# Four engines' step orders rearranged in a two-layer transformer written with orders by hand

## The chip, the cores and the metric

The kernel runs on one core of a Trainium2 chip. The metric is the time of one execution on the device in microseconds. TensorE is called PE here, VectorE DVE, ScalarE ACT, GpSimd POOL and SyncE SP, as in the profile.

## The reference

Eight sequences ("batches") of 256 tokens with 128 features pass through two layers, post-normed. What matters, cut from the reference:

```python
# layer 0: attention, 16 query heads over 4 key/value heads, rotary positions
q, k, v = rope(x @ Wq), rope(x @ Wk), x @ Wv
x = layernorm(x + softmax(q @ k.T * SCALE) @ v @ Wo + bo)
# layer 0: linear layer on activations rounded to a 6-bit grid, blocks of 32
qx, s = mx_quantize(x)          # scale = blockwise max |x| / 7.5
x = layernorm(x + (qx * s) @ quantized(W).T + b)
# layer 1: local attention in segments of 64, global one over segment means
x = layernorm(x + local_attention(x) + global_attention(segment_means(x)))
# layer 1: mixture of 8 experts, each token to the expert of the largest logit
g, e = top1(softmax(x @ Wr + br))
out = layernorm(x + g * (relu(x @ W1[e] + b1[e]) @ W2[e] + b2[e]))
```

All of it is float32, with products of split high and low parts where the rounding matters.

## The kernel before

**Stages.** A batch goes through three turns. In a turn the engines do, interleaved, layer 0's projections of the newest batch, layer 0's attention and quantised layer of the batch one back, and layer 1 of the batch two back. Turns 0, 1 and 2 are written out, turns 3 to 7 are a hardware loop, and a tail takes the last two batches to the end (`sweep`, L555).

**Orders by hand.** Each compute engine has a string of steps for a turn and one for the tail (L114 to L178). A step is `kind.number`, with one mark for the batch one back and two for two back, as in `S.5'`. An engine does its steps strictly in the order of its string; each step waits on semaphores for what it reads and for the room that it writes. So the strings alone set the order of the work, and a step that waits holds all that stand behind it on its engine.

**Layer 0's steps.** PE: `X` (transpose of the batch), `Q.0` to `Q.7`, `K`, `V` (projections), `S` (scores of a pair of heads), `Peven`, `Podd` (transposes of the probabilities), `O` (times V), `f_Wo`, `f_xdT` and `f_F` (the quantised layer). DVE: `qrt`, `krt` (rotary products), `max`, `rsums`, `f_stats`, `f_norm`, `f_quant`. ACT: `exp`, `PTeven`, `PTodd`, `oT`. POOL: `qrope`, `norm` (probabilities divided by their sums, L710), `f_z`, `f_xd`, and the reciprocal roots of `f_stats` (L678). S.c needs qrope.c and the free bank of pair c-2, which exp clears; exp needs max; norm needs rsums, which needs exp; Peven needs norm.

**Layer 1's steps.** `t_x2T` transposes what f_norm.1 of DVE wrote (L791 from `xa`, L1430); then the local and global attention (`t_QK`, `t_V`, `t_kL`, `t_vL`, `t_SL`, `t_Gp`, `t_SG`, `t_PL`, `t_OL`, `t_Y3`), the norm (`t_stats.2`, `t_norm.2`), the logits (`t_x3T`, `t_LG`) and the route (`t_route`, `t_pos`, `t_slot`). For batches 0 to 6 POOL scatters the rows by expert into a buffer in HBM (`t_scatter`, two indirect DMAs). ACT first fills that buffer with empty rows (`empty`, eight DMAs, L1259, once). The setup of the weights are the steps `w` (once, with the first batch). `brows` (once, in POOL) sets w1 and wq to zero, when they are no longer needed, for the biases that SP loads there.

**The tail.** In the tail the last batch goes through layer 1, and then all eight experts densely: `t_1hot`, `t_up.e`, `t_down.e`, `t_moe`, `t_stats.3`, `t_norm.3` and the store. The scattered rows of the other seven are fetched as 11 pairs of blocks of 128 rows by SP (L642), each block with the number of its expert in a register, and go through `z_T` (transpose, L1030), `z_hi`, `z_lo` (ACT and DVE, split in two parts), `z_up` (L1048 to L1051), `z_relu`, `z_hT` (L1060), `z_hTs`, `z_down` (L1072, L1074), `z_stats`, `z_rstd`, `z_norm` and `z_out` (POOL, two indirect stores, L748). z_up.0 waits for the biases and for the last batch's exp; z_T.c waits for z_lo.c-1, z_up.c for z_relu.c-2, z_hT.c for z_relu.c.

In the loop DVE's cast of `t_slot` stands at L1613, f_norm.1 of DVE at L1430, qrt at L1457 and max at L1465. f_norm and f_stats have steps of the same name in POOL: those add the bias to the normed rows, and take the reciprocal root. `sweep`, which reads the strings:

```python
for i in ... : turn(newest=i, one_back=i - 1, two_back=i - 2)   # turns 0 to 7, 3 on in a loop
for kind, c, back in steps(tail):
    step(B - back, kind, c)
```

Of the kernel before, what the change touches and what calls it, by code (L numbers as in the profile page):

```python
# [111 lines left out]


PE_ORDER = """  # L114
    Q.5' w.0' Peven.1' O.0' S.3' Podd.1' w.1' f_xdT.0'' Q.6' w.2' f_F.0'' Peven.2' Q.7' S.4' Podd.2' O.1' X.0 w.3'
    w.4' t_x2T.0'' Peven.3' S.5' Podd.3' t_QK.0'' w.5' w.6' K.0 Peven.4' O.2' t_V.0'' S.6' Podd.4' O.3' w.7'
    t_SL.1'' t_SL.0'' O.4' Peven.5' t_Gp.0'' S.7' t_SG.0'' Podd.5' w.8' w.9' t_PL.0'' O.5' t_OL.0'' Peven.6' K.1
    t_oLT.0'' Podd.6' t_Y3.0'' Peven.7' Q.0 O.6' Q.1 t_x3T.0'' Podd.7' S.0 O.7' t_LG.0'' V.0 Q.2 f_Wo.0' f_Wo.1' S.1
    Q.3 t_pos.0'' Peven.0 Q.4 S.2 Podd.0
"""  # L120
PE_TAIL = """
    Q.5' O.0' Peven.1' S.3' Podd.1' f_xdT.0'' Q.6' f_F.0'' O.1' Peven.2' Q.7' Podd.2' S.4' t_x2T.0'' Peven.3'
    t_QK.0'' Podd.3' O.2' S.5' t_V.0'' t_SL.1'' t_SL.0'' Peven.4' t_Gp.0'' S.6' t_SG.0'' Podd.4' t_PL.0'' O.3'
    t_OL.0'' Peven.5' t_oLT.0'' S.7' Podd.5' t_Y3.0'' O.4' Peven.6' O.5' Podd.6' t_x3T.0'' Peven.7' t_LG.0'' Podd.7'
    O.6' t_pos.0'' O.7' f_Wo.0' f_Wo.1' z_T.0' f_xdT.0' f_F.0' z_T.1' z_up.0' z_T.2' t_x2T.0' t_QK.0' z_up.1' t_V.0'
    t_SL.1' t_SL.0' z_T.3' t_Gp.0' t_SG.0' z_hT.0' t_PL.0' z_up.2' t_OL.0' z_hT.1' t_oLT.0' z_T.4' z_down.0' z_T.5'
    t_Y3.0' z_up.3' z_hT.2' z_down.1' z_down.2' z_hT.3' t_x3T.0' z_up.4' z_T.6' t_LG.0' z_up.5' t_1hot.0' z_hT.4'
    z_T.7' z_down.3' z_up.6' z_hT.5' z_T.8' t_up.0' z_down.4' z_T.9' z_up.7' z_hT.6' t_up.1' t_down.0' z_down.5'
    z_down.6' z_T.10' z_up.8' z_hT.7' z_up.9' z_down.7' z_hT.8' t_up.2' t_down.1' t_up.3' z_hT.9' z_up.10' z_down.8'
# [13 lines left out]
    t_expL.0'' PTeven.4' PTodd.4' t_expG.0'' t_pLT.0'' t_pLT1.0'' exp.12' exp.13' t_oLTsb.0'' t_oGT.0'' oT.3'
    PTeven.5' PTodd.5' exp.14' exp.15' oT.4' PTeven.6' PTodd.6' t_x3Tsb.0'' oT.5' PTeven.7' t_lexp.0'' PTodd.7'
    oT.6' empty.0' oT.7' f_xdTsb.0' z_hi.0' z_hi.1' z_hi.2' t_x2Tsb.0' t_qL.0' z_relu.0' t_expL.1' t_expL.0'
    z_relu.1' t_expG.0' z_hTs.0' t_pLT.0' t_pLT1.0' z_hi.3' t_oLTsb.0' z_hi.4' t_oGT.0' z_relu.2' z_hTs.1' z_hTs.2'
    z_relu.3' t_x3Tsb.0' t_x3hi.0' z_hi.5' z_hTs.3' z_hi.6' t_lexp.0' z_relu.4' z_relu.5' z_hTs.4' z_hi.7'
# [4 lines left out]
    qrt.7' max.8' max.9' f_norm.1'' t_means.0'' rsums.4' xTlo.0 max.10' max.11' w.0' rsums.5' krt.0 t_kL.0'' w.1'
    max.12' t_vL.0'' max.13' t_sL.1'' t_sL.0'' t_G.0'' w.2' t_sG.0'' rsums.6' max.14' max.15' w.3' t_softG.0''
    t_oL.0'' rsums.7' krt.1 t_stats.2'' qrt.0 w.4' w.5' w.6' t_norm.2'' qrt.1 max.0 max.1 t_route.0'' t_route.1''
    w.7' rsums.0 w.8' w.9' qrt.2 f_stats.0' max.2 max.3 qrt.3 f_norm.0' f_quant.0' rsums.1 qrt.4 max.4 max.5
# [3 lines left out]
    qrt.7' f_norm.1'' max.8' max.9' t_means.0'' t_kL.0'' max.10' max.11' rsums.4' t_vL.0'' t_sL.1'' t_sL.0''
    rsums.5' t_G.0'' t_sG.0'' max.12' max.13' t_softG.0'' t_oL.0'' rsums.6' max.14' max.15' t_stats.2'' rsums.7'  # L160
    t_norm.2'' t_route.0'' t_route.1'' t_slot.0'' z_table.0' f_stats.0' f_norm.0' f_quant.0' f_quant.1' f_quant.2'
    z_lo.0' f_stats.1' z_lo.1' f_norm.1' t_means.0' z_lo.2' t_kL.0' t_vL.0' t_sL.1' t_sL.0' t_G.0' t_sG.0'
# [11 lines left out]
    f_norm.1'' qrope.6' qrope.7' norm.4' norm.5' norm.6' t_stats.2'' norm.7' t_scatter.0'' f_res.0' f_stats.0'
    f_norm.0' f_z.0' f_xd.0' f_stats.1' f_norm.1' t_stats.2' z_rstd.0' z_rstd.1' z_out.0' z_out.1' z_rstd.2'
    z_rstd.3' z_out.2' z_out.3' z_rstd.4' z_rstd.5' z_rstd.6' z_out.4' z_rstd.7' z_out.5' z_out.6' z_rstd.8'
    z_out.7' z_rstd.9' z_out.8' z_rstd.10' z_out.9' z_out.10' t_stats.3'
# [1526 lines left out]
```

## Time and profile before

| what | value |
|---|---|
| median of three runs | 585.82 us (581.4 to 586.93) |
| the profiled execution | 587.34 us, span 585.0 us |
| mean granted clock of PE | 0.939 |
| busy: PE, DVE, ACT, POOL | 474.0, 390.8, 303.7, 273.8 us |

The span is the time between the first and the last instruction of the profiled execution; the execution has 2.3 us around it. Busy times of engines overlap, so none of them is a time by itself.

### The profile page before, as it was taken

The page shows a single profiled execution, that of the slowest core. Times are in us where ns is not written, and L with a number is a line of the kernel's source. Part 1 is how long each engine was busy: PE and PEld are TensorE (multiplying, and loading weights), DVE is VectorE, ACT ScalarE, POOL GpSimd, SP SyncE. Part 2 cuts the span into 40 slices and gives each one's busy share as a digit, 9 for nine tenths or more (in the row PEclk, how much of TensorE's full clock was granted, in tenths as well). Part 3 has the DMA queues.
Part 4 walks back from the last instruction along what each step waited for, and adds up shares of the span by engine and source line. Part 5 has one row for each costly group of instructions (what it writes and reads, how often), then busy time and mean ns, then how long its engine had stood idle before and what let it go on. Part 6 is the DMA issues. An engine that isn't in the chain of part 4 may idle for free.

```text
span 585.0 us, 11886 instructions
## 1 busy us (share of the span) xinstructions
PE 474.0 (81%) x3563; PEld 353.7 (60%) x3563; DVE 390.8 (67%) x1123; ACT 303.7 (52%) x913; POOL 273.8 (47%) x276
## 2 busy tenths in 40 slices
...
DMA packets 31279, 19.24 MB, mean 33 GB/s; under 512 B 3093, under 2 KB 29758, under 8 KB 31244
## 3 DMA queue, kind: packets, MB, share of 16 engines
...
q8 instruction: 17, 0.28, 0.2%
...
## 4 chain that ended last, share of the span: by engine, by line
issue 28%; DVE 24%; PE 21%; POOL 14%; ACT 5%; ACTq 4%; DMA 1%; DVEq 1%; SPq 0%; POOLq 0%
POOL probs L710 5%; PE pS L867 5%; DVE negmax L1465 5%; ACTq L1259 4%; ACT probs L1190 3%; PE pF L910 3%; PE pP L881 3%; DVE qrt L1457 3%; POOL out L748 2%; PE pO L895 2%; DVE xa L1430 2%; POOL xb L685 2%; POOL krope L699 1%; POOL rstd L678 1%; POOL zrstd L744 1%
## 5 line engine op out<-in xcount | busy, mean ns | idle before, releaser
L710 POOL TENSOR_TENSOR probs<-probs,rsums 128x1024 f32<-128x1024 f32 x64 | 121.1, 1893 | 150.9 <-DVE rsums L1472 148.5
L1190 ACT ACTIVATE probs<-pS,negmax 128x256 f32<-128x256 f32 x256 | 117.4, 471 | 79.0 <-DVE negmax L1465 53.5
L1198 ACT ACTIVATE probsT<-pP 128x512 f32<-128x512 f32 x128 | 76.9, 601 | 81.6 <-PE pP L881 79.8
L867 PE MATMUL pS<-kd,qrope 64*128 64x256 f32 x512 | 78.5, 428 | 25.9 <-ACT probs L1190 25.6
L1465 DVE TENSOR_REDUCE negmax<-pS 128x2 f32<-128x512 f32 x128 | 82.7, 683 | 19.3 <-PE pS L867 19.1
L881 PE MATMUL pP<-cst,probs 128*128 128x128 f32 x512 | 83.8, 288 | 7.4 <-POOL probs L710 3.7
L881 PEld LDWEIGHTS pP<-cst,probs 128*128 128x128 f32 x512 | 56.6, 144 | 31.9 <-issue 27.0
L895 PE MATMUL pO<-probsT,V 128*64 128x256 f32 x512 | 72.6, 406 | 0.8 <-ACT oT L1204 0.6
L867 PEld LDWEIGHTS pS<-kd,qrope 64*128 64x128 f32 x512 | 46.9, 197 | 42.6 <-ACT probs L1190 29.9
L705 POOL TENSOR_TENSOR qrope<-qrt 128x256 f32<-128x256 f32 x64 | 47.3, 744 | 19.4 <-DVE qrt L1457 17.7
L796 PE MATMUL pQ<-xT_hi,wq_hi 128*128 128x256 f32 x128 | 43.0, 336 | 13.3 <-DVE qrt L1457 12.5
L1190 ACT ACTIVATION_READ_ACCUMULATOR probs<-pS,negmax 128x1 f32 x256 | 52.1, 204 | 0.0
L895 PEld LDWEIGHTS pO<-probsT,V 128*64 128x64 f32 x512 | 33.5, 141 | 24.9 <-issue 11.5
L1472 DVE RECIPROCAL rsums<-psums 128x4 f32<-128x4 f32 x64 | 11.2, 175 | 55.7 <-ACT probs L1190 53.5
L1457 DVE TENSOR_TENSOR qrt<-pQ,cst 128x512 f32<-128x512 f32 x64 | 43.8, 685 | 6.0 <-PE pQ L798 5.7
L678 POOL TENSOR_TENSOR rstd<-var,epow 128x2 f32<-128x2 f32 x25 | 17.6, 706 | 62.4 <-DVE var L1412 62.4
L796 PEld LDWEIGHTS pQ<-xT_hi,wq_hi 128*128 128x128 f32 x128 | 25.2, 197 | 24.6 <-DVE qrt L1457 21.5
L797 PE MATMUL pQ<-xT_lo,wq_hi 128*128 128x256 f32 x128 | 37.1, 290 | 0.0
L798 PE MATMUL pQ<-xT_hi,wq_lo 128*128 128x256 f32 x128 | 36.9, 288 | 0.0
L1204 ACT ACTIVATE oT<-pO 128x256 f32<-128x256 f32 x64 | 24.7, 385 | 18.7 <-PE pO L895 18.7
L910 PE MATMUL pF<-wo,oT 128*128 128x128 f32 x256 | 30.7, 279 | 0.5 <-ACT oT L1204 0.5
L910 PEld LDWEIGHTS pF<-wo,oT 128*128 128x128 f32 x256 | 30.0, 196 | 1.3 <-ACT oT L1204 1.3
...
## 6 DMA issues: line engine op xcount, KB each, us to landing
...
```

The lines of the kernel that those rows point to most:

```text
L705: g.tensor_tensor(qrope[:, c % 2, :], qrt[:, c % 2, 0:N], qrt[:, c % 2, N:2 * N], ALU.add).then_inc(qrope_ready, 1)
L710: g.tensor_tensor(probs[:, c % 2], probs[:, c % 2], rsums[:, c % 2, :].unsqueeze(2).to_broadcast([P, 2 * TT, N]), ALU.mult).then_inc(probs ...
L796: mm(o, a_hi, b_hi, start=True, stop=False)
L797: mm(o, a_hi, b_lo, start=False, stop=False)
L867: last = mm(pS[:, h, t * N:(t + 1) * N], qrope[rows, c % 2, t * P:(t + 1) * P], kd[rows, kv, :], start=True, stop=True)
L881: last = tr(pP[:, kt * N + t * P:kt * N + (t + 1) * P], probs[:, c % 2, h * TT + t, kt * P:(kt + 1) * P], ident)
L895: last = mm(pO[h * DH:(h + 1) * DH, 0:N], V[:, kt, kv * DH:(kv + 1) * DH], probsT[:, c % 2, h, kt * N:(kt + 1) * N], start=(kt == 0), stop ...
L910: last = mm(pF[:, c * D:(c + 1) * D], oT[:, p, c * P:(c + 1) * P], wo[:, p, :], start=(p == 0), stop=(p == PAIRS - 1))
L1190: s.activation(probs[:, pair % 2, k, :], pS[:, h, t * N:(t + 1) * N], ACT.Exp, bias=negmax[:, pair % 2, k:k + 1], accum_out=psums[:, pair ...
L1198: s.activation(probsT[:, c % 2, h, :], pP[:], ACT.Copy).then_inc((pTeven_ready, pTodd_ready)[h], 1)
L1457: v.tensor_tensor(qrt[:, c % 2, :], pQ[:].rearrange("p a c -> p (a c)"), cossin, ALU.mult).then_inc(qrt_ready, 1)
L1465: v.tensor_reduce(negmax[:, pair % 2, h * TT:(h + 1) * TT], pS[:, h, :].rearrange("p (t k) -> p t k", k=N), AX.X, ALU.max, negate=True).th ...
```

## The change

Only the eight strings change; no step is added, dropped or rewritten, and the code that reads the strings is the same. In the loop the cut between two turns moves (S.2 and Podd.0 of PE, and their like on the other engines, now open the next turn, which by itself changes no order). Beside that:

- PE: X.0 and t_x2T change places around O.1 and Peven.3, K.0 goes to after Podd.5, Podd.7 ahead of Q.1, t_pos ahead of Q.3, and the one-time steps w lie elsewhere.
- ACT: `empty` goes from ahead of exp.0 of batch 1 to behind PTeven.0 of batch 1; t_x2Tsb, t_qL, t_expL, t_lexp and xT move by one to three steps.
- DVE: f_norm.1 goes from behind to ahead of max.8 and max.9, qrt.7 from ahead of them to behind; t_kL, t_vL, rsums.5, rsums.6, krt.0, qrt.2, rsums.0, t_route.1 and w move.
- POOL: norm.4, qrope.6 and norm.5 stand around t_scatter, qrope.7 behind norm.5; qrope.2 goes ahead of f_stats.0, qrope.3 from there to after norm.1; brows from between qrope.0 and qrope.1 to between norm.6 and f_norm.1.
- The tails: PE takes z_up.0, z_T.1 and z_T.2 ahead of f_xdT and z_hT.0, z_up.1 and z_up.2 ahead of t_x2T, and most of the sorted work ahead of t_up.0; the other engines' z steps follow. DVE has z_lo.0 between f_quant.0 and f_quant.1 and the z_stats and z_norm of more pairs ahead of t_norm.2 and t_route.1.

The core of the diff:

```diff
 PE_TAIL (from f_Wo.1 on)
-z_T.0' f_xdT.0' f_F.0' z_T.1' z_up.0' z_T.2' t_x2T.0' t_QK.0' z_up.1' t_V.0'
-t_SL.1' t_SL.0' z_T.3' t_Gp.0' t_SG.0' z_hT.0' t_PL.0' z_up.2' t_OL.0' z_hT.1' t_oLT.0' z_T.4' z_down.0' z_T.5'
-t_Y3.0' z_up.3' z_hT.2' z_down.1' z_down.2' z_hT.3' t_x3T.0' z_up.4' z_T.6' t_LG.0' z_up.5' t_1hot.0' z_hT.4'
...
-z_hT.10' z_down.9' t_down.2' t_up.4' t_down.3' z_down.10' t_up.5' t_down.4' t_up.6' t_down.5' t_up.7' t_down.6'
-t_down.7' t_moe.0'
+z_T.0' z_up.0' z_T.1' z_T.2' f_xdT.0' z_hT.0' f_F.0' z_up.1' z_up.2'
+t_x2T.0' z_hT.1' z_T.3' t_QK.0' z_down.0' z_hT.2' z_T.4' t_V.0' t_SL.1' t_SL.0' z_up.3' t_Gp.0' z_T.5' z_down.1'
+t_SG.0' z_hT.3' z_T.6' z_up.4' t_PL.0' z_down.2' t_OL.0' z_up.5' z_T.7' t_oLT.0' z_down.3' t_Y3.0' z_hT.4'
+z_up.6' z_hT.5' z_T.8' z_up.7' z_down.4' z_T.9' z_up.8' t_x3T.0' z_down.5' t_LG.0' z_hT.6' z_up.9' z_T.10'
+z_hT.7' z_down.6' t_1hot.0' z_hT.8' z_down.7' z_up.10' t_up.0' z_hT.9' z_down.8' t_up.1' t_down.0' t_up.2'
+t_down.1' z_hT.10' z_down.9' z_down.10' t_up.3' t_down.2' t_up.4' t_down.3' t_up.5' t_down.4' t_up.6' t_down.5'
+t_up.7' t_down.6' t_down.7' t_moe.0'
 DVE_TAIL (from t_slot on)
-z_table.0' f_stats.0' f_norm.0' f_quant.0' f_quant.1' f_quant.2' z_lo.0' f_stats.1' z_lo.1' f_norm.1' t_means.0' z_lo.2'
...
-t_softG.0' t_oL.0' z_lo.3' z_lo.4' z_stats.0' t_stats.2' t_norm.2' z_norm.0' z_stats.1' z_lo.5' z_norm.1'
-t_x3lo.0' t_route.0' t_route.1'
+z_table.0' f_stats.0' f_norm.0' f_quant.0' z_lo.0' f_quant.1' f_quant.2' z_lo.1' z_lo.2' f_stats.1' f_norm.1'
...
+t_G.0' z_lo.5' t_sG.0' t_softG.0' z_norm.0' z_stats.1' z_norm.1' t_oL.0' z_lo.6' z_stats.2' z_norm.2' t_stats.2'
+z_lo.7' z_stats.3' z_lo.8' z_lo.9' t_norm.2' z_norm.3' z_stats.4' t_x3lo.0' t_route.0' z_norm.4' z_stats.5'
+t_route.1'
 DVE_ORDER
-qrt.7' max.8' max.9' f_norm.1'' t_means.0'' rsums.4' xTlo.0 max.10' max.11' w.0' rsums.5' krt.0 t_kL.0''
+max.8' max.9' qrt.7' rsums.4' xTlo.0 max.10' max.11' w.0' t_means.0'' t_kL.0'' rsums.5'
...
+qrt.6 f_stats.1' rsums.3 t_slot.0'' f_norm.1'
 ACT_ORDER
-oT.7' t_lexp.0'' w.9' empty.0' exp.0 exp.1
+empty.0'' PTodd.0' exp.4' exp.5'
...
+oT.7' w.9' exp.0 t_lexp.0'' exp.1 Vsb.0 exp.2 exp.3 PTeven.0
 POOL_ORDER
-norm.4' qrope.6' qrope.7' norm.5' norm.6' f_norm.1'' w.0' f_res.0' norm.7' krope.0 t_stats.2'' qrope.0 brows.0''
-qrope.1 norm.0 f_stats.0' qrope.2 qrope.3 f_norm.0' f_z.0' norm.1 qrope.4 f_xd.0' norm.2 qrope.5 f_stats.1'
-norm.3 t_scatter.0''
+qrope.7' norm.6' brows.0'' f_norm.1'' w.0' f_res.0' norm.7' krope.0 t_stats.2'' qrope.0 qrope.1 norm.0 qrope.2
+f_stats.0' f_norm.0' f_z.0' norm.1 qrope.3 qrope.4 f_xd.0' norm.2 qrope.5 f_stats.1' norm.3 norm.4 qrope.6
+t_scatter.0'' norm.5
 PE_ORDER (around S.5)
-Q.7' S.4' Podd.2' O.1' X.0 w.3' w.4' t_x2T.0'' Peven.3' S.5' Podd.3' t_QK.0'' w.5' w.6' K.0 Peven.4'
+Q.7' w.3' S.4' Podd.2' w.4' t_x2T.0'' w.5' O.1' Peven.3' X.0 S.5' Podd.3' w.6' w.7' t_QK.0'' Peven.4'
```

## Rows read from the trace of the kernel before

**Rows 1.** The page, section 1: busy time, share of the span, instructions.

```profile
PE 474.0 (81%) x3563; PEld 353.7 (60%) x3563; DVE 390.8 (67%) x1123; ACT 303.7 (52%) x913; POOL 273.8 (47%) x276
```

**Rows 2.** Windows: us, busy time of each engine, PE's granted clock, DMA.

```profile
235.50:269.50 34.00, 33.21 (x286) 25.07 (x284) 22.40 (x61) 23.02 (x68) 16.02 (x14) 1.00 0.03 10
269.50:291.50 22.00, 16.89 (x121) 11.91 (x120) 19.83 (x54) 11.78 (x41) 14.04 (x15) 1.00 0.01 3
242.90:300.00 57.10, 51.20 (x401) 37.81 (x400) 42.32 (x116) 34.45 (x106) 29.65 (x28) 0.97 0.02 7
300.00:355.50 55.50, 49.57 (x401) 36.68 (x400) 42.18 (x116) 34.34 (x106) 29.65 (x28) 1.00 0.02 7
291.20:294.60 3.40, 3.40 (x17) 2.37 (x15) 2.17 (x6) 1.57 (x6) 2.18 (x3) 0.57 0.06 20
499.40:513.10 13.70, 6.31 (x22) 4.90 (x23) 7.67 (x27) 1.81 (x5) 3.26 (x5) 0.52 0.25 59
530.00:578.30 48.30, 43.81 (x315) 38.55 (x313) 30.17 (x155) 17.09 (x36) 28.48 (x32) 1.00 0.07 20
```

**Rows 3.** Timeline of PE in a loop turn: start, us, and idle before.

```profile
288.95 0.44 PE L813 MATMUL pQ<-cst,x_in 128*128 128x128 f32 x2 [0.97 <-DVE qrt L1457]
290.66 0.44 PE L791 MATMUL pT<-cst,xa 128*128 128x128 f32 x2 [1.27 <-DVE xa L1430]
```

**Rows 4.** Timeline of PE in the tail, around batch 7's quantised layer.

```profile
498.72 0.44 PE L1030 MATMUL pQ<-cst,probs 128*128 128x128 f32 x2 [2.64 <-DMA probs<-rows_by_expert]
505.20 0.69 PE L791 MATMUL pF<-cst,xd 128*128 128x128 f32 x2 [6.04 <-POOL xd L760]
...
511.15 0.64 PE L791 MATMUL pT<-cst,xa 128*128 128x128 f32 x2
```

**Rows 5.** Timeline of DVE in the tail, first step of f_quant.1.

```profile
501.07 0.29 DVE L1319 TENSOR_SCALAR pw<-z 128x256 uint32<-128x256 uint32 x1 [0.80 <-POOL z L755]
```

**Rows 6.** Timeline of PE in the tail: a z_up's first, its follower, a z_hT.

```profile
513.64 0.47 PE L1048 MATMUL pS<-w,first_rows 128*128 x1
...
514.93 1.09 PE L938 MATMUL pT<-wT,aT 128*64 128x128 f32 x16
...
531.30 0.60 PE L1060 MATMUL pP<-cst,probsT 128*128 128x128 f32 x4
```

**Rows 7.** Waits of PE from 511.6 to 578.3: total, times, longest.

```profile
PE pS L1048 <- issue: 3.3, 12, 0.5
PE pT L965 <- DVE vG L1532: 1.2, 1, 1.2
```

**Rows 8.** Timeline of DVE at the start of the tail.

```profile
469.27 1.64 DVE L1532 TENSOR_TENSOR vG<-vG,cst 16x128 f32<-16x128 f32 x1
```

**Rows 9.** Timeline of DVE in a loop turn, and the cast in the tail.

```profile
286.60 1.71 DVE L1613 CAST slot<-row_no 128x2 int32<-128x2 f32 x1
...
288.82 1.27 DVE L1465 TENSOR_REDUCE negmax<-pS 128x2 f32<-128x512 f32 x2
290.01 0.59 DVE L1430 TENSOR_SCALAR xa<-y,mean,rstd 128x128 f32<-128x128 f32 x2
...
489.96 0.17 DVE L1613 CAST slot<-row_no 128x2 int32<-128x2 f32 x1
```

**Rows 10.** Timeline of POOL in the same loop turn.

```profile
286.39 1.89 POOL L710 TENSOR_TENSOR probs<-probs,rsums 128x1024 f32<-128x1024 f32 x1
```

**Rows 11.** Timeline of ACT and of PE around the eight transfers of `empty`.

```profile
69.27 25.16 ACTq L1259 DMA_DIRECT2D rows_by_expert<-empty  x8
...
96.52 2.08 PE L867 MATMUL pS<-kd,qrope 64*128 64x256 f32 x8 [22.06 <-ACT probs L1190]
```

**Rows 12.** Groups of POOL by line: busy us, mean ns of one, idle before.

```profile
L723 POOL MEMSET w<- 128x2048 f32 x1 | 1.8, 1809 | 0.0
```

**Rows 13.** Timeline of POOL, norm.7 of batch 1.

```profile
138.49 1.89 POOL L710 TENSOR_TENSOR probs<-probs,rsums 128x1024 f32<-128x1024 f32 x1 [0.84 <-DVE rsums L1472]
```

**Rows 14.** Timeline of POOL in the tail, one store of a z_out.

```profile
572.66 1.04 POOL L748 DMA_INDIRECT out<-kd  x1 [0.19 <-issue]
```

More of the change, by code:

```diff
@@ L114 @@
 PE_ORDER = """
[L115 to L119, printed above, removed]
+    S.2' Podd.0' w.0' w.1' Q.5' Peven.1' O.0' S.3' Podd.1' f_xdT.0'' Q.6' f_F.0'' Peven.2' w.2' Q.7' w.3' S.4'
@@ L120 @@
+    Podd.2' w.4' t_x2T.0'' w.5' O.1' Peven.3' X.0 S.5' Podd.3' w.6' w.7' t_QK.0'' Peven.4' O.2' t_V.0'' S.6' Podd.4'
+    O.3' w.8' t_SL.1'' t_SL.0'' O.4' Peven.5' t_Gp.0'' S.7' t_SG.0'' Podd.5' K.0 t_PL.0'' O.5' t_OL.0'' Peven.6' K.1
+    t_oLT.0'' Podd.6' t_Y3.0'' Peven.7' Q.0 O.6' Podd.7' Q.1 t_x3T.0'' S.0 O.7' t_LG.0'' w.9' V.0 Q.2 f_Wo.0'
+    f_Wo.1' S.1 t_pos.0'' Q.3 Peven.0 Q.4
 """
 PE_TAIL = """
[L122 removed]
```

68 lines of the change are left out of this document (33 added, 35 removed).

## The prediction

> **How I read the profile.** The busy shares come first [rows 1]: PE is busy for 474.0 of 585.0 us and no engine more, so the run is bound by turns, and only a reading by stage says what a reordering is worth.
>
> The windows give the stages [rows 2]. A turn of the loop takes 57.1 us (242.9 to 300.0) or 55.5 us (300.0 to 355.5), one after the other. Two parts make it up. From the step S.5 to the end of f_Wo.1 (235.5 to 269.5) PE is busy for 33.21 of 34.0 us: PE is the bound. From there to the next S.5 (269.5 to 291.5) DVE is busy for 19.83 of 22.0 us and PE for 16.89: DVE's strict order is the bound. PE's two longest waits there are 0.97 us of X.0 for qrt.7 and 1.27 us of t_x2T for f_norm.1, and S.5 begins right behind [rows 3].
>
> The 1.6 us between a long and a short turn are the clock: from 291.2 to 294.6 PE is granted 0.57 of full speed on average, nearly all of it the lower level of 1.2 GHz, while before, from 235.5 on, it has 1.00 [rows 2]. Ahead of the fall lie those two waits, but the turns without a fall have them too. Such a fall comes in every second turn, four times ahead of the tail.
>
> The tail (from 444 on) is where PE's order changes most. After f_Wo.1 PE waits 2.64 us for the first sorted rows, does z_T.0, then nothing for 6.04 us, until POOL has made xd, the last of batch 7's quantising [rows 4]. From 499.4 to 513.1 it is busy for 6.31 of 13.7 us at 0.52 of its clock; from 530.0 to 578.3 it is busy for 43.81 of 48.3 us at full clock [rows 2]. So the tail has one hole, some 13 us long, and behind it TensorE is nearly the bound up to t_down.7. The forecast rests on that reading.
>
> **Tail, the sorted blocks taken up earlier.** Today z_up.0 stands behind f_xdT and f_F, and z_T.1 and z_T.2 too. Changed, z_T.0, z_up.0, z_T.1 and z_T.2 stand ahead of f_xdT; z_hT.0, z_up.1 and z_up.2 lie between f_xdT and t_x2T. z_up.0 needs z_hi.0 and z_lo.0; z_lo.0 now lies in DVE between f_quant.0 and f_quant.1, where DVE waits 0.80 us for POOL's z anyway [rows 5], so f_xdT comes no later. Before t_x2T (511.15 now [rows 4]) three pieces more are then done: z_up.1, z_up.2 and z_hT.0. A z_up takes 1.29 us (513.64 to 514.93) and a z_hT 0.60 [rows 6]; a z_up also has an issue gap of 3.3 us in 12, 0.28 us, in it [rows 7]. Together 2 x 1.57 + 0.60 = 3.7 us leave the part in which PE is the bound: **-3.7**. If PE were not the bound there, this would be 0; 43.81 of 48.3 us busy speaks for nearly all of it.
>
> With PE at work through the hole, some of its low clock goes: the work from 511.15 to 513.1 ran at half speed, 1 us lost; I take half of it back, **-0.5** (0 to -3, if the clock stays high through the hole). z_T.2 no longer stands right ahead of t_x2T, **-0.4**, its length at that clock. Further on, batch 7's attention has waits of PE of its own, the longest 1.2 us for vG, which the z steps now stand in front of [rows 7]: **-1.0** (0 to -2.6 with the shorter ones). The tail's sum is -5.6.
>
> The last steps have more pairs t_up, t_down behind z_down.10 and fewer ahead, with no more work in all; what follows t_down.7 (moeT, the norm, the store) stays. POOL's sorted output starts earlier along with its blocks, so it isn't the end.
>
> **Tail, its first part (444 to 496).** Q.7 stands behind t_x2T, which costs t_x2T nothing and S.4 less. vG took 1.64 us at 469.27, the longest of its kind, held there while POOL was in a norm [rows 8]; norm.5, norm.4 and qrope.6 now lie elsewhere in POOL's order. I take **-1.0** (-1.6 to +0.6, a Q step late).
>
> **Loop, f_norm.1 ahead of max.8, qrt.7 behind max.9.** By lengths alone t_x2T could run 1.9 us earlier: max.8 and max.9 took 1.27 us and stood ahead of f_norm.1's 0.59 with qrt.7 [rows 9]. But DVE's cast in t_slot took 1.71 us from 286.60, where the same form took 0.17 in the tail [rows 9]: it ended as POOL's norm.3 did, 286.39 plus 1.89 [rows 10]. f_norm.1, put right behind it, begins at 288.2 to 288.3, as qrt.7 does today. max.9 then ends at 288.2 + 0.6 + 1.2 = 290.0 against 290.09, and exp.8, exp.9 and S.5 stay where they are. X.0 and t_x2T were never the last that S.5 waits for; their idle time merges into one piece. **0 per turn** (+0.4 to -0.4; six turns, 2.4 us either way).
>
> The Trainium skill, page "SBUF — State Buffer", section "Who interferes with whom", has a rule that speaks against this edit: VectorE and GpSimd share a port pair under an exclusive lock, and copies, casts and tensor_scalar in a two-port mode can be blocked for the whole of a GpSimd instruction. By it f_norm.1, a tensor_scalar, would stand still until norm.3 ends, as the cast did; the trace agrees, 1.71 against 0.17 us. Without the rule the sum would have up to 1.9 us a turn more in it.
>
> K.0, Podd.7 and t_pos change places inside PE's unbroken part, t_kL, t_vL and rsums.6 where DVE waits for PE, qrope.2 and qrope.3 by a POOL step of about 0.7 us, qrope.7 still ends well before S.7: nothing, each covered by the work of that part; without the cover each costs its length, in the 2.4 us above. The w steps run once, during turn 1's loading.
>
> **Start.** ACT issues eight transfers that empty the sorted rows, 25.16 us from 69.27; PE waits 22.06 us with S.1 behind them [rows 11]. Changed, exp.0 to exp.3, Vsb and PTeven.0 of batch 1 stand ahead, and then the eight, behind which all the same comes to a stop, as nothing else makes exp.4. The stall is moved, not covered; what DVE and POOL can do beneath it (batch 0's f_ steps) is what it gains. **-1.0** (-3 to +1).
>
> brows in POOL sets w1 to zero in 1.81 us and wq, half as long, in about 1 [rows 12], 2.8 us, now ahead of norm.7 in turn 2, which waited 0.84 us [rows 13]. **+1.0** once (0 to +2).
>
> **Clock in the loop.** Four falls of 1.6 us: -6.4 if all go; +4.8 if three more turns get one. One longer wait of PE in place of two speaks for more, the rest of the order for no change: **0**.
>
> **Sum.** -5.6 - 1.0 + 0 - 1.0 + 1.0 + 0 = -6.6 us. The profiled execution took 587.34 us (span 585.0), which would become 580.7; the median of the three runs is 585.82, 581.4 to 586.93, and on it the forecast is 579.2, said as 579. A difference within 1%, 5.9 us, is about what can't be told from none here.
>
> **Rivals.**
> 1. Faster: the four falls go as well, 579.2 - 6.4 = 572.8. For it: the waits ahead of them change shape. Against: turns with the same waits have no fall. Chance 0.14.
> 2. No change: the tail's filling only lengthens other waits. z_stats.3, z_lo.8 and z_lo.9 stand in DVE ahead of t_norm.2, so that t_x3T and the routing come some 8 us later by my walk through the orders; if PE then lacks sorted work, the 5.6 us are lost: 584.8. Chance 0.13.
> 3. Slower: z_norm.4 stands in DVE ahead of t_route.1. It waits for z_rstd.4 in POOL, that for z_out.1, and a z_out is two stores of about 1 us each with gaps (1.04 us for one) [rows 14]. t_1hot waits for t_route.1, all experts for t_1hot. By my walk t_1hot comes at 549 and PE has sorted steps up to 554.7; from there each us is one at the end, and from 6.6 us past it the change loses. With four blocks' output in the way, 3.3 us each, it is 13: 579.2 + 13 = 592.2. Against it: POOL's part of the sorted work would begin earlier too, with its pairs. Chance 0.10.
> 4. A fall in every turn, the rest as forecast: 579.2 + 4.8 = 584.0. Chance 0.08.
> 5. The change doesn't do what it says: the sorted rows land so late (the wait of 2.64 us grows) that PE still has nothing to do before xd: 585. Chance 0.05.
>
> The forecast has 0.50, from 575 to 583; 0.36 of it lies below 580, as the tail's bounds lie lower. **Range** 571 to 587: below, rival 1 with the tail somewhat better; above, rivals 2, 4 and 5 with the loop's 2.4. Faster by over 1%: 0.14 + 0.36 = 0.50; slower: rival 3, and 0.02 of rival 4 without the tail's gain, 0.12; within: 0.38.
>
> **What would show it.** PE's wait of 6.04 us ahead of f_xdT splits, with z_up.0 in it; t_down.7 ends 5 to 6 us sooner after f_Wo.1 than today (578.3 after 498.72 - 2.64 = 496.1 [rows 2, 4]); S.5 stays 22.0 us behind f_Wo.1 in the loop; f_norm.1 is held until norm.3 ends; the eight transfers begin some 10 us later. Wrong would make it: turns much under 55 us, or all of 57; PE idle ahead of t_up.0; a start that gains more than 3 us.

## The result, and the profile after

The changed kernel takes 563.81 us in the median of four runs (562.8 to 566.5), the kernel before 584.85 beside it (581.4 to 586.93): a ratio of 0.965, interval 0.959 to 0.971. The forecast was 579, range 571 to 587. The span of the profiled execution goes from 585.0 to 560.6 us, 24.4 less. The medians lie only 21.0 us apart: the profiled execution of before (587.34 us) is longer than all four runs there, that of the changed kernel (562.87 us) is the second shortest of its four. So some 3 of the 24.4 us are the choice of executions.

Where the 24.4 us come from, by the starts of S.5 and the ends of f_Wo.1 and t_down.7 in the two timelines of PE (batch number behind the step):

| stretch | before | after | difference | forecast |
|---|---|---|---|---|
| start to S.1, 0 | 26.43 | 25.67 | -0.76 | 0 |
| S.1, 0 to f_Wo.1, 0 (w) | 48.03 | 45.48 | -2.55 | 0 |
| f_Wo.1, 0 to S.5, 1 (the eight transfers) | 45.68 | 44.36 | -1.32 | -1.0 |
| S.5, 1 to f_Wo.1, 1 (brows) | 37.12 | 32.50 | -4.62 | +1.0 |
| f_Wo.1, 1 to S.5, 7: six times f_Wo.1 to S.5 | 132.97 | 135.71 | +2.74 | 0 |
| the same: five times S.5 to f_Wo.1 | 172.40 | 164.01 | -8.39 | 0 |
| S.5, 7 to f_Wo.1, 7 | 33.45 | 29.69 | -3.76 | -1.0 |
| f_Wo.1, 7 to t_down.7 | 82.15 | 76.38 | -5.77 | -5.6 |
| t_down.7 to the end | 6.82 | 6.82 | 0.00 | 0 |

The first row differs from run to run (24.2 to 26.4 us in all kernels here) and is no effect of the change. The tail is as forecast. The rest of the gain came from stretches that the forecast had at nothing or at a loss. The five parts S.5 to f_Wo.1 of the loop got 0.87 us shorter each, 4.4 us, and lost three falls of the clock at 1.56 us for one at 0.7. The +2.74 of the six parts f_Wo.1 to S.5 is the other fall that is left, 1.1 us, and 0.2 to 0.4 us in each.

The windows of the changed kernel: a turn's part up to f_Wo.1, its part up to S.5, two falls of the clock, the hole in the tail, the saturated end, and the tail's first part (columns as in [rows 2]):

```profile
224.80:257.50 32.70, 32.39 (x281) 24.67 (x282) 23.74 (x59) 22.26 (x66) 18.57 (x17) 1.00 0.04 12
257.50:279.70 22.20, 16.86 (x122) 11.91 (x122) 20.16 (x56) 11.81 (x41) 11.09 (x11) 1.00 0.00 0
316.20:319.80 3.60, 3.41 (x14) 2.38 (x14) 2.49 (x8) 1.47 (x6) 2.53 (x3) 0.56 0.00 0
333.20:337.00 3.80, 3.80 (x20) 2.56 (x18) 1.74 (x4) 3.01 (x12) 1.52 (x1) 0.56 0.00 0
480.30:490.70 10.40, 6.46 (x27) 5.59 (x28) 5.81 (x16) 1.91 (x5) 1.95 (x3) 0.51 0.27 64
505.50:553.80 48.30, 44.44 (x348) 39.36 (x348) 30.51 (x158) 17.32 (x37) 28.81 (x32) 1.00 0.07 21
447.70:477.40 29.70, 25.76 (x223) 18.24 (x223) 20.27 (x67) 16.18 (x49) 15.50 (x15) 1.00 0.03 11
```

Against [rows 2]: PE's unbroken part is 32.7 us long where it was 34.0 in that window (33.54 from S.5 to f_Wo.1), with less idle time in it; DVE's part is still 22.2 us with DVE busy for 20.2; only two falls are left ahead of the tail, both in one turn, and the tail's first part has none; the hole at the lower clock is 10.4 instead of 13.7 us long.

In a turn of the loop, PE's timeline at S.5, then DVE's and POOL's, against [rows 3, 9, 10]:

```profile
277.13 0.44 PE L791 MATMUL pT<-cst,xa 128*128 128x128 f32 x2 [1.89 <-DVE xa L1430]
...
279.69 0.49 PE L867 MATMUL pS<-kd,qrope 64*128 64x256 f32 x2 [0.30 <-ACT probs L1190]
```

```profile
274.85 1.72 DVE L1613 CAST slot<-row_no 128x2 int32<-128x2 f32 x1
276.49 0.59 DVE L1430 TENSOR_SCALAR xa<-y,mean,rstd 128x128 f32<-128x128 f32 x2
277.00 1.27 DVE L1465 TENSOR_REDUCE negmax<-pS 128x2 f32<-128x512 f32 x2
```

```profile
274.65 1.89 POOL L710 TENSOR_TENSOR probs<-probs,rsums 128x1024 f32<-128x1024 f32 x1
```

The two waits are one of 1.89 us, the cast still ends as norm.3 does (274.65 + 1.89 = 276.54), f_norm.1 begins right there, and S.5 comes 22.2 us behind f_Wo.1: this edit does what was forecast, nothing beyond the forecast's 0.4 us either way (22.0 us before).

In the tail, PE's timeline against [rows 4]:

```profile
481.10 0.69 PE L1030 MATMUL pQ<-cst,probs 128*128 128x128 f32 x2 [3.68 <-DMA probs<-rows_by_expert]
483.83 0.58 PE L1048 MATMUL pS<-w,first_rows 128*128 x1 [2.05 <-issue]
...
487.59 0.66 PE L1030 MATMUL pQ<-cst,probs 128*128 128x128 f32 x2 [1.09 <-DVE wq_hi L1644]
488.04 0.63 PE L791 MATMUL pF<-cst,xd 128*128 128x128 f32 x2
...
493.87 0.38 PE L791 MATMUL pT<-cst,xa 128*128 128x128 f32 x2
```

z_up.0, z_T.1 and z_T.2 lie in the hole, and f_xdT (488.04) no longer waits for xd. But it comes 10.62 us behind f_Wo.1 where it came at 9.12, as those three stand ahead of it.

Two places that the forecast had not read show a part of the rest. First DVE's t_norm.2 in turn 2, with POOL's qrope.0 and memsets of brows and PE's t_x3T, in the kernel before:

```profile
143.58 3.41 DVE L1430 TENSOR_SCALAR xrow<-y,mean,rstd 128x128 f32<-128x128 f32 x2 [0.19 <-POOL rstd L678]
```

```profile
143.47 0.74 POOL L705 TENSOR_TENSOR qrope<-qrt 128x256 f32<-128x256 f32 x1
144.14 1.81 POOL L723 MEMSET w<- 128x2048 f32 x1
145.88 0.96 POOL L724 MEMSET wq<- 128x1024 f32 x1
```

```profile
147.05 0.44 PE L791 MATMUL pT<-cst,xrow 128*128 128x128 f32 x2 [2.63 <-DVE xrow L1430]
```

and after, DVE and POOL:

```profile
138.67 0.97 DVE L1430 TENSOR_SCALAR xrow<-y,mean,rstd 128x128 f32<-128x128 f32 x2 [0.19 <-POOL rstd L678]
```

```profile
129.98 1.81 POOL L723 MEMSET w<- 128x2048 f32 x1
131.73 0.96 POOL L724 MEMSET wq<- 128x1024 f32 x1
...
134.04 1.91 POOL L710 TENSOR_TENSOR probs<-probs,rsums 128x1024 f32<-128x1024 f32 x1
```

t_norm.2 began ahead of the memsets, but behind qrope.0 (143.47 to 144.21), which the memsets follow without a pause, and it ended with them. PE waited 2.63 us for it, and its clock fell right behind. Moved, the memsets meet no such instruction. Second, DVE's w.1 in turn 1, before and after:

```profile
50.29 2.02 DVE L1358 TENSOR_TENSOR w_lo<-w,w_hi 128x512 fp32r<-128x512 f32 x1
```

```profile
48.76 0.66 DVE L1358 TENSOR_TENSOR w_lo<-w,w_hi 128x512 fp32r<-128x512 f32 x1
```

Before, POOL's norm.5 runs from 49.88 to 51.77 and the subtraction ends behind it; behind that stand max.12 and so exp.12 and S.7:

```profile
49.88 1.89 POOL L710 TENSOR_TENSOR probs<-probs,rsums 128x1024 f32<-128x1024 f32 x1 [3.12 <-DVE rsums L1472]
```

```profile
54.93 1.13 PE L867 MATMUL pS<-kd,qrope 64*128 64x256 f32 x8 [2.46 <-ACT probs L1190]
```

### The profile page after: what moved, and what is told of

Read it like the earlier page. It is cut to its first block, busy times and chain, and to the rows that moved or that the text cites. A ratio compares the mean times of both kernels' runs of the same rounds, so it can differ in the third digit from the quotient of the medians.

```text
span 560.6 us, 11884 instructions
## 1 busy us (share of the span) xinstructions
PE 460.4 (82%) x3563; PEld 346.9 (62%) x3563; DVE 397.4 (71%) x1123; ACT 301.2 (54%) x913; POOL 273.7 (49%) x276
## 4 chain that ended last, share of the span: by engine, by line
issue 26%; DVE 25%; PE 22%; POOL 16%; ACTq 4%; ACT 4%; DMA 2%; DVEq 1%; SPq 1%; POOLq 0%
POOL probs L710 5%; PE pS L867 4%; ACTq L1259 4%; DVE negmax L1465 4%; ACT probs L1190 3%; PE pO L895 3%; PE pP L881 3%; DVE qrt L1457 2%; POOL qrope L705 2%; POOL out L748 2%; DVE hot L1583 2%; POOL rows_by_expert L738 2%; POOL rstd L678 2%; PE pQ L796 1%; POOL xb L685 1%
## 5 line engine op out<-in xcount | busy, mean ns | idle before, releaser
L881 PE MATMUL pP<-cst,probs 128*128 128x128 f32 x512 | 83.7, 287 | 25.8 <-ACT probsT L1198 22.2
L881 PEld LDWEIGHTS pP<-cst,probs 128*128 128x128 f32 x512 | 55.3, 143 | 57.2 <-issue 47.1
L867 PE MATMUL pS<-kd,qrope 64*128 64x256 f32 x512 | 76.1, 418 | 4.7 <-ACT probs L1190 4.2
L895 PE MATMUL pO<-probsT,V 128*64 128x256 f32 x512 | 70.2, 396 | 1.3 <-ACT oT L1204 0.7
L1190 ACT ACTIVATION_READ_ACCUMULATOR probs<-pS,negmax 128x1 f32 x256 | 53.4, 209 | 0.0
L895 PEld LDWEIGHTS pO<-probsT,V 128*64 128x64 f32 x512 | 32.0, 137 | 24.6 <-issue 12.7
```

Of the source, the lines that this page charges most:

```text
L867: last = mm(pS[:, h, t * N:(t + 1) * N], qrope[rows, c % 2, t * P:(t + 1) * P], kd[rows, kv, :], start=True, stop=True)
L881: last = tr(pP[:, kt * N + t * P:kt * N + (t + 1) * P], probs[:, c % 2, h * TT + t, kt * P:(kt + 1) * P], ident)
L895: last = mm(pO[h * DH:(h + 1) * DH, 0:N], V[:, kt, kv * DH:(kv + 1) * DH], probsT[:, c % 2, h, kt * N:(kt + 1) * N], start=(kt == 0), stop ...
L1190: s.activation(probs[:, pair % 2, k, :], pS[:, h, t * N:(t + 1) * N], ACT.Exp, bias=negmax[:, pair % 2, k:k + 1], accum_out=psums[:, pair ...
```

## The experiments

Twelve kernels ran. Only orders differ in all of them, no work is left out. Each ratio is to the kernel before in the same comparison; the changed kernel's own is 0.965 (0.959 to 0.971). Where an interval overlaps that one (loop_only, brows_back, kl_back, loop_parts_back, late_fill), or a kernel differs little from the one before, the reading rests on the stretch in the one profiled execution of each.

**1. The tail's strings alone, and the loop's strings alone.** The four tail strings, or the four loop strings, of the changed kernel go into the kernel before, with the steps at the seam put where the cut needs them:

```diff
 tail_only, at the head of the changed tails
+ACT:  Vsb.0' exp.2' exp.3' PTeven.0'
+DVE:  f_norm.1''
+POOL: norm.4' qrope.6' norm.5'
 loop_only: these steps leave the old tails, and PE's begins with S.2' Podd.0'
```

> The kernel before with the four tail strings of the changed kernel, its loop strings kept. Theory A, the gains of the stretches add up: f_Wo.1 of batch 7 to t_down.7 goes from 82.15 to about 76.4 us, and S.5 to f_Wo.1 of batch 7 from 33.45 to about 29.7 us as the clock doesn't fall there: 584.85 - 5.8 - 3.8 = 575.3. Rival B, the fall of the clock at 485.8 belongs to what the loop left behind: the first part keeps 33 us and the time is about 579. Both leave everything ahead of 444 us as it was.

> The kernel before with the four loop strings of the changed kernel, its tail strings kept. Theory A: all that the changed kernel gains ahead of S.5 of batch 7 (462.63 to 447.73, 14.9 us) comes here, and the tail takes its old 33.5 + 82.2 us: about 570. Rival B, the start of the tail gains by how the loop ends: about 566.

tail_only takes 578.45 us, 0.986 (0.978 to 0.994); loop_only 569.46, 0.967 (0.961 to 0.973). tail_only fits theory A, by its stretches and, on the scale of 584.85, by its ratio (576.4 against 575.3). The stretches add up: in tail_only f_Wo.1 to t_down.7 takes 76.44 us and S.5 to f_Wo.1 29.69; loop_only keeps 82.20 in the one and has 32.25 in the other. tail_only's windows of the tail's two parts:

```profile
461.00:490.70 29.70, 25.74 (x223) 18.24 (x223) 20.28 (x67) 16.22 (x49) 13.25 (x12) 1.00 0.02 6
490.70:567.20 76.50, 63.71 (x467) 54.55 (x466) 49.59 (x218) 25.40 (x55) 33.66 (x39) 0.93 0.13 33
```

loop_only has no fall of the clock between turn 1 and the tail, tail_only three. Its profile gains 3 us more than was expected: 1.9 ahead of S.5 of batch 7, where the changed kernel's two falls are missing, and 1.2 in the stretch behind.

**2. brows alone, forth and back.**

```diff
 brows_only, POOL_ORDER of the kernel before
-... norm.6' f_norm.1'' ... qrope.0 brows.0'' qrope.1
+... norm.6' brows.0'' f_norm.1'' ... qrope.0 qrope.1
 brows_back: the reverse in the changed kernel
```

> The kernel before with brows alone moved in POOL, from behind qrope.0 to behind norm.6. Theory A: brows' memsets, 144.14 to 146.85, held DVE's t_norm.2 of turn 2 (3.42 us where it takes 0.94 in other turns), so PE waited 2.6 us for t_x3T and the clock fell for 3.5 us behind that. Moved, both go: about 4.3 us less, 580.5, and t_norm.2 takes about 0.95 us. Rival B, the prediction's term: norm.7 comes later and the run is 1.0 us longer, 585.8. Rival C: only the wait goes and the fall stays, 582.3.

> The changed kernel with brows of POOL alone put back behind qrope.0. Theory A: t_norm.2 of turn 2 is held again for about 2.5 us, t_x3T comes that late, and S.5 to f_Wo.1 of turn 2 goes from 32.50 to 35 us, with a fall of the clock behind it at times: 2.4 to 4 us more, 566 to 568 on the scale of 563.8. Rival B: by the changed order DVE is far enough ahead of PE that the hold is covered: within 1 us.

brows_only: 584.44 us, 0.9935 (0.990 to 0.997). The forecast's cost is there and its sign is still wrong. PE, then DVE:

```profile
142.28 0.66 PE L881 MATMUL pP<-cst,probs 128*128 128x128 f32 x4 [1.05 <-POOL probs L710]
```

```profile
144.75 0.96 DVE L1430 TENSOR_SCALAR xrow<-y,mean,rstd 128x128 f32<-128x128 f32 x2 [0.19 <-POOL rstd L678]
```

Peven.7 waits 1.05 us for norm.7, which is the +1.0 of the sum; in the changed kernel, whose other orders move too, PE is idle for 0.16 us in that whole stretch and not even this wait is left. And t_norm.2 takes 0.96 us instead of 3.41, which the sum did not have. S.5 to f_Wo.1 of turn 2 goes from 37.12 (35.72 in tail_only, where the clock doesn't fall there) to 34.34. brows_back: 569.65 us, 0.971 (0.966 to 0.976). t_norm.2 takes 3.41 us again, and that part 36.36 us instead of 32.50, with the fall of the clock back in it:

```profile
138.96 3.41 DVE L1430 TENSOR_SCALAR xrow<-y,mean,rstd 128x128 f32<-128x128 f32 x2 [0.19 <-POOL rstd L678]
```

```profile
143.00:146.90 3.90, 3.90 (x20) 2.07 (x19) 1.29 (x2) 0.81 (x3) 0.72 (x1) 0.56 0.02 4
```

**3. The start: empty alone, w.1 alone.**

```diff
 empty_only, ACT_ORDER of the kernel before
-Vsb.0' exp.2' exp.3' PTeven.0' PTodd.0' ... w.9' empty.0' exp.0 exp.1
+Vsb.0' exp.2' exp.3' PTeven.0' empty.0'' PTodd.0' ... w.9' exp.0 exp.1
 w1_first, DVE_ORDER of the kernel before
-w.0' rsums.5' krt.0 t_kL.0'' w.1' max.12'
+w.0' w.1' rsums.5' krt.0 t_kL.0'' max.12'
```

> The kernel before with empty alone moved in ACT, from ahead of exp.0 of batch 1 to behind PTeven.0 of batch 1. Theory A, as forecast: the eight transfers start some 10 us later and f_Wo.1 of batch 0 to S.5 of batch 1 gets about 1.5 us shorter (45.7 to 47.7 us in the kernels with the old place, 44.1 to 45.7 in those with the new one): 587 - 1.5. Rival B: the stall only moves, 0. Rival C: the clock is back earlier, as PE has work for longer ahead of the stall, and the rest of the turn gains as well: 3 us.

> The kernel before with w.1 of DVE moved ahead of rsums.5, t_kL and krt.0, right behind w.0; nothing else. Theory A: w.1's subtraction (2.02 us at 50.29) is held by POOL's norm.5, which rsums.5 releases; started ahead of it, it takes 0.66 us, max.12 and exp.12 come about 1.8 us earlier, PE's wait of 2.46 us ahead of S.7 goes to under 1, and f_Wo.1 of batch 0 ends 1.5 us earlier, at about 71.8 against 73.1 to 74.5. Rival B: S.7 waits for something else in ACT's order, and f_Wo.1 ends within 0.4 us of 73.2.

empty_only: 582.30 us, 0.992 (0.989 to 0.995). f_Wo.1 of batch 0 to S.5 of batch 1 takes 42.32 us, where the kernels with the old place have 45.68 to 47.66 and the others with the new one 44.14 to 45.69. That stretch in the kernel before and in empty_only:

```profile
74.46:120.14 45.68, 19.87 (x117) 14.11 (x117) 20.72 (x57) 13.92 (x50) 13.66 (x13) 0.66 0.68 153
```

```profile
71.43:113.75 42.32, 19.85 (x117) 14.01 (x117) 18.92 (x53) 11.37 (x41) 11.84 (x12) 0.68 0.88 192
```

PE's busy time is the same and its idle time is 3.3 us less. The one long wait is 19.95 us instead of 22.06 [rows 11], as exp.0 to PTeven.0 and S.1 run ahead of the stall, and the waits behind it (the longest 1.62 us, for qrt) are nearly gone, against a new one of 1.91 us ahead of it. More than forecast.

w1_first, one run (584.98 us, no verdict from it), for its rows, DVE and then PE:

```profile
48.27 0.68 DVE L1358 TENSOR_TENSOR w_lo<-w,w_hi 128x512 fp32r<-128x512 f32 x1
```

```profile
52.23 1.14 PE L867 MATMUL pS<-kd,qrope 64*128 64x256 f32 x8 [0.51 <-ACT probs L1190]
```

The subtraction takes 0.68 us, S.7 waits 0.51 instead of 2.46 us, and S.1 to f_Wo.1 of batch 0 takes 45.50 us, where four kernels with the old order have 46.79 to 46.82, and the kernel before, with a fall of the clock there, 48.03. So it is worth 1.3 us in that stretch, and one step moved by three places does there what all the changed strings do (45.48). (The ends of f_Wo.1 that the expectation names also hold the different starts.)

**4. The swap of f_norm.1 alone.**

```diff
 fnorm_only, the kernel before
 DVE
-qrt.7' max.8' max.9' f_norm.1''
+f_norm.1'' max.8' max.9' qrt.7'
 PE
-O.1' X.0 w.3' w.4' t_x2T.0'' Peven.3' S.5'
+t_x2T.0'' O.1' w.3' w.4' Peven.3' X.0 S.5'
```

> The kernel before with f_norm.1 of DVE ahead of max.8, max.9 and qrt.7, and t_x2T of PE ahead of O.1, X.0 behind Peven.3; nothing else. Theory A: f_norm.1 is held until POOL's norm.3 ends, S.5 stays 22.0 us behind f_Wo.1 and the two waits of PE become one of about 2 us; the falls of the clock behind S.5 go away with that: 588.4 less about 5, 583. Rival B: the falls have to do with the rest of the loop's order: the stretches stay 22.0 and 33.5 or 35.1 us and the time stays within 1 us of the kernel before. Rival C: f_norm.1 isn't held, S.5 comes 1 to 2 us earlier in each turn: 575 to 580.

584.55 us, 0.998 (0.995 to 1.001): nothing, as forecast. PE's waits are those of the changed kernel, S.5 is where it was:

```profile
289.17 0.44 PE L791 MATMUL pT<-cst,xa 128*128 128x128 f32 x2 [1.89 <-DVE xa L1430]
...
291.73 0.70 PE L867 MATMUL pS<-kd,qrope 64*128 64x256 f32 x4 [0.30 <-ACT probs L1190]
```

The falls of the clock stay (three ahead of the tail), so theory A is wrong on them and B right: one long wait in place of two is not what ends them. C is out.

**5. Parts of the loop put back.**

```diff
 kl_back, DVE_ORDER of the changed kernel
-t_means.0'' t_kL.0'' rsums.5' w.1' t_vL.0'' max.12'
+t_means.0'' rsums.5' t_kL.0'' w.1' max.12' t_vL.0''
 loop_parts_back: the same, and in PE_ORDER
-Podd.7' Q.1 t_x3T.0'' S.0
+Q.1 t_x3T.0'' Podd.7' S.0
```

> The changed kernel with Podd.7 of PE put back behind t_x3T and t_kL, t_vL of DVE put back behind rsums.5 and max.12. Theory A: these two edits took 0.3 us each out of PE's unbroken part (waits ahead of t_SL.0 and around Q.1); put back, S.5 to f_Wo.1 goes from 32.67 to about 33.3 us: six turns, 3.6 us more, 567.5 on the scale of 563.8. Rival B: the part shortened by K.0's or t_SG's place, and no more than 0.1 us per turn comes back. For the clock: if falls come back in every second turn as well, it was these waits; if not, it was something else in the loop.

> The changed kernel with t_kL and t_vL of DVE alone put back, behind rsums.5 and max.12. Theory A: this is the larger part of what loop_parts_back gave back (S.5 to f_Wo.1 of 33.65 instead of 32.67 us, and three to four falls of the clock ahead of the tail): 33.3 us and falls in every second turn, about 569 on the scale of 563.8. Rival B: Podd.7's place did it; here the part takes 32.7 to 32.9 us and the time is within 1.5 us of the changed kernel. Rival C: each takes its half in length, but falls come only with both.

kl_back: 568.47 us, 0.968 (0.963 to 0.973); S.5 to f_Wo.1 takes 33.18 us instead of 32.67. loop_parts_back: 572.73, 0.977 (0.971 to 0.983); it takes 33.65, longer than before the change (33.54). So t_kL and t_vL are worth 0.5 us a turn and Podd.7 another 0.5, half as much again as was expected: with t_kL put back t_SL.0 starts 0.16 us later and S.7 waits 0.50 us instead of 0.19, and with Podd.7 behind t_x3T PE waits 0.26 us for qrt ahead of Q.1. The windows of that part, kl_back and then loop_parts_back with one of its falls:

```profile
225.45:258.63 33.18, 32.54 (x281) 24.54 (x281) 23.43 (x59) 22.30 (x66) 18.55 (x17) 1.00 0.04 12
```

```profile
226.00:229.60 3.60, 3.60 (x18) 2.42 (x16) 1.44 (x4) 2.79 (x12) 1.62 (x1) 0.53 0.00 0
284.75:318.40 33.65, 32.68 (x281) 24.59 (x281) 23.35 (x59) 22.29 (x66) 18.57 (x17) 1.00 0.04 12
```

loop_parts_back has four falls in the loop again, kl_back one there and two in the tail. Rival C of kl_back comes nearest.

**6. The hole in the tail.**

```diff
 late_fill, PE_TAIL of the changed kernel
-z_T.0' z_up.0' z_T.1' z_T.2' f_xdT.0' z_hT.0'
+z_T.0' f_xdT.0' z_up.0' z_T.1' z_T.2' z_hT.0'
```

> The changed kernel with f_xdT of batch 7 ahead of z_up.0, z_T.1 and z_T.2 in PE's tail, as in the kernel before; the other engines keep the changed orders. Theory A: the hole ahead of f_xdT opens again (6 us of PE idle), and z_up.0 and two z_T come behind it; what was done in the hole is paid where PE is the bound: 1.6 + 2 x 0.4 us = 2.4 us and some of the clock, f_Wo.1 to t_down.7 79 us, time 566.5. Rival B: the pieces that count are z_up.1, z_up.2 and z_hT.0 between f_xdT and t_x2T, which still fit: less than 1 us more.

567.33 us, 0.968 (0.963 to 0.973). The interval overlaps the changed kernel's, the stretch is clear: f_Wo.1 to t_down.7 takes 80.10 us instead of 76.38. f_xdT comes 1.3 us earlier, behind 4.97 us of waiting, and t_x2T 10.76 us behind it instead of 5.83. Theory A, at a higher price than its 2.4 us. From f_Wo.1 to t_x2T, in the changed kernel and then in late_fill, and PE's two waits in late_fill:

```profile
477.42:493.87 16.45, 8.85 (x41) 7.38 (x41) 9.57 (x36) 3.00 (x7) 3.72 (x6) 0.69 0.25 58
```

```profile
477.65:497.74 20.09, 9.61 (x41) 8.36 (x41) 9.57 (x36) 3.00 (x7) 3.45 (x6) 0.58 0.26 58
```

```profile
481.33 0.69 PE L1030 MATMUL pQ<-cst,probs 128*128 128x128 f32 x2 [3.67 <-DMA probs<-rows_by_expert]
486.98 0.69 PE L791 MATMUL pF<-cst,xd 128*128 128x128 f32 x2 [4.97 <-POOL xd L760]
```

The whole loss lies there: 2.9 us are idle time of PE (10.48 against 7.60) and 0.8 a longer busy time, as the lower clock lasts to 497.8 instead of 490.6.

**7. A version that beats both.** If the cast of t_slot, held under norm.3, keeps max.8 and so S.5 waiting, max.8 should stand ahead of t_slot:

```diff
 slot_last, the changed kernel
 DVE_ORDER (and max.8' max.9' qrt.7' leave the heads of loop and tail)
-rsums.3 t_slot.0'' f_norm.1'
+rsums.3 max.8 max.9 qrt.7 f_norm.1' t_slot.0''
 PE_ORDER
-t_x2T.0'' w.5' O.1' Peven.3' X.0 S.5' Podd.3'
+w.5' O.1' X.0 Peven.3' S.5' t_x2T.0'' Podd.3'
 PE_TAIL: Q.7' ahead of S.4'
 slot_last_tail, in its place
 PE_TAIL
+Peven.2' Q.7' S.4' Podd.2' O.1' Peven.3' S.5' t_x2T.0'' Podd.3' t_QK.0'' O.2' t_V.0''
 DVE_TAIL
+rsums.4' max.10' max.11' t_means.0'' t_kL.0'' t_vL.0''
 ACT_TAIL
+exp.8' exp.9' oT.1' PTeven.3' t_x2Tsb.0'' PTodd.3' t_qL.0'' exp.10' exp.11'
```

> The changed kernel with t_slot of DVE put behind max.8, max.9, qrt.7 and f_norm.1 at the end of the turn, t_x2T of PE behind S.5, X.0 behind O.1, and Q.7 of PE's tail ahead of S.4. Theory A: t_slot's cast, held until POOL's norm.3 ends, is what keeps max.8 (332.46) behind S.4's end (330.12), and so S.5. With max.8 ahead of it S.5 starts about 2 us earlier after f_Wo.1 in each turn (20.2 instead of 22.2), and the cast takes 0.17 us when no norm runs: 563.8 less up to 12, about 553. Rival B, qrope.5, norm.3 or ACT's exp hold S.5 where it is: within 1.5 us of 563.8. Rival C: t_x2T behind S.5 makes layer 1 late and the PE-bound part gives back what the other gained: about 562.

> The loop of slot_last, and a tail that goes on in the loop's order: Q.7 ahead of S.4, O.1, Peven.3 and S.5 of batch 7 ahead of t_x2T, with ACT's and DVE's tails to match. In slot_last the stretch f_Wo.1 to S.5 of batch 7 took 28.18 us. Theory A: that was t_x2T and t_QK ahead of S.5, and two falls of the clock; now it takes 20.4, the next one 2 to 4 us more (t_V is later): 559 - 4 = 555. Rival B: layer 1's chain is what sets the end of that stretch, and the time stays at 559.

slot_last: 559.08 us, 0.949 (0.944 to 0.955); slot_last_tail: 554.64, 0.945 (0.939 to 0.950), below the changed kernel's 0.965 with no overlap. f_Wo.1 to S.5 takes 20.36 us instead of 22.23, PE's unbroken part 33.03 instead of 32.67. DVE in slot_last_tail, and the window of that stretch:

```profile
272.58 1.29 DVE L1465 TENSOR_REDUCE negmax<-pS 128x2 f32<-128x512 f32 x2 [0.63 <-PE pS L867]
...
274.38 0.59 DVE L1430 TENSOR_SCALAR xa<-y,mean,rstd 128x128 f32<-128x128 f32 x2
...
275.66 0.17 DVE L1613 CAST slot<-row_no 128x2 int32<-128x2 f32 x1
```

```profile
255.20:275.60 20.40, 16.57 (x119) 11.79 (x119) 18.57 (x56) 11.69 (x41) 11.09 (x11) 1.00 0.00 0
```

max.8 now waits for PE's S.4, not for DVE's own order, and the cast takes 0.17 us, as norm.3 has ended by then. In the second kernel f_Wo.1 to S.5 of batch 7 is 20.34 us against 28.18 in the first, of which the next stretch takes back 1.2 (34.50 against 33.33). Between turn 1 and the tail no fall of the clock is left in it.

## Why the prediction was wrong, and where it was right

**Right: the tail, by a sum whose terms partly cancel.** -5.6 was forecast, -5.77 came, and -5.71 with the tail's strings alone. late_fill shows that the filled hole is worth 3.7 us of it. Inside it, t_x2T did not come 0.4 us earlier but 1.4 later behind f_Wo.1 (16.45 against 15.07). The step "so f_xdT comes no later" was wrong: the first sorted rows let PE wait 3.68 us, z_up.0 another 2.05, and f_xdT stands behind both, 1.5 us later. From t_x2T to t_down.7 it is 59.93 against 67.08 us, 7.15 less: 4.9 of busy time (the 3.7 of work done earlier and 1 of half clock) and 2.2 of idle time. That these come to the forecast's sum within 0.2 us is partly luck.

**Right: f_norm.1 and qrt.7.** fnorm_only confirms zero, and the cast is held under norm.3 in all traces but those of slot_last and slot_last_tail, which move it. Rivals 2 and 3 did not come about: PE is busy for 44.44 of 48.3 us up to t_down.7, though t_x3T came 7.3 us later behind t_x2T, nearly the 8 us of the forecast's walk through the orders.

**Wrong: "brows ... +1.0".** The step priced what the memsets cost at their new place, and that was right to 0.05 us with brows moved alone, though in the changed kernel even this cost is gone. It never asked what they cost at the old one: 2.45 us of t_norm.2. Moving a step has two ends. The prediction read such a hold in two rows, the cast and vG (which takes 0.28 us instead of 1.64 in the changed kernel), and did not look for other rows of DVE that are too long for their form. Two more such rows, 3.41 and 2.02 us, lay in stretches that it called settled.

**Wrong: "The w steps run once, during turn 1's loading" and -1.0 for the start.** S.1 of batch 0 to S.5 of batch 1 lost 3.9 us (93.71 to 89.84), not 1.0. The profile of before has a fall of the clock of 1.2 us ahead of the stall, which doesn't show in that sum: three kernels of the old order without it (tail_only, brows_only, fnorm_only) have 93.73 to 94.44. w1_first, at 92.59, shows over 1 us in one held subtraction; empty_only, at 89.14, shows that the eight transfers' new place alone can be worth over 4 us, beyond the bound of -3. The two don't add up: the eight kernels with the changed start have 89.6 to 91.2. A part of the difference is PE's wait for qrt ahead of the stall, 3.59 us in the changed kernel and 1.91 in empty_only.

**Wrong: "K.0, Podd.7 and t_pos change places inside PE's unbroken part, t_kL, t_vL ... : nothing, each covered by the work of that part".** That part had waits of its own: 33.54 us with 0.79 us idle. The moves took 0.87 us a turn from it without a fall, five times in the loop's sum: 0.47 of idle time, and 0.4 as the same steps in the other order are busy for 32.35 instead of 32.74 us, for which no run shows the reason. kl_back and loop_parts_back put a price on the moves, 0.5 us each. Around t_kL DVE did not wait for PE (it works without a wait from 240.7 to 249.4); PE waited for DVE and ACT.

**Wrong: "Clock in the loop", put at 0.** The mechanism stood as rival 1, with 0.14. Between turn 1 and the tail's hole five falls were seen before (behind 147.8, 178.6, 291.2, 403.8, 485.8), two after. By the stretches with and without one, a loop fall costs 1.56 us and the long one ahead of f_Wo.1 of batch 7 2.9 (33.45 against 30.58 in fnorm_only, which has none there); so the tail's first part is -0.9 by its order, as forecast with -1.0 (PE's wait of 1.47 us for vG is gone), and -2.9 by the clock. Four short ones and the long one, less the two after (1.8 us), make the falls some 7 of the 24.4 us (4 x 1.5 + 2.9 - 1.8).

What starts a fall is not settled. It is not the two waits as such (fnorm_only). PE's idle time in a turn without a fall, its length less its busy time in the windows, doesn't settle it either. It is 6.3 us in loop_parts_back (55.90 less 49.58) with four falls in the loop, 5.9 before with three and 4.2 in slot_last_tail with none; but it is 6.0 in kl_back with one, and the same changed loop, at 5.6, has two in the changed kernel and none in loop_only. Each count is that of one profiled execution, and executions differ: thirteen of the kernel before in one comparison took 584.45 to 592.65 us, at a mean granted clock of 0.945 to 0.931. So the 7 us are what these two executions show, not a fixed worth of the change. The Trainium skill, page "TensorE: Matmul & The Clock Gate", section "Part 1", has the lower level as the default that activity lifts. The runs agree as far as this: each fall in the loop comes within 1.6 us of a wait of PE of 1.2 to 1.9 us. Turns with the same waits and no fall are in every run.
